# Row totals of the last graph layer summed by accumulating DMAs instead of by GpSimd

**Trace summary.** The page is one execution under the profiler, slowest core; times in us unless marked ns, Lnnn a source line. Parts: engine busy times, 40 slices in busy tenths (PEclk is TensorE's granted clock), DMA queues, the critical chain, the costliest instruction groups (busy, mean ns, idle before and its releaser), DMA issues.

```text
span 385.6 us, 7551 instructions
## 1 busy us (share of the span) xinstructions
PE 373.9 (97%) x2548; PEld 344.1 (89%) x2548; DVE 341.0 (88%) x774; ACT 249.0 (65%) x516; POOL 130.2 (34%) x140
## 2 busy tenths in 40 slices
PE   7999999999999999999999999999999999989884
PEld 5888889999999999999999998898888898989884
DVE  5899899899997698999899779989988998898993
ACT  3544599989778566787778796223432567357882
POOL 1282021101210152333233011035100499379992
PEclk9999999999999999999999999999999999999999
DMA  7996034334100001000000000000000000010011
GB/s 237 372 381 216 0 81 83 58 69 74 22 3 0 2 2 31 27 1 2 3 0 2 0 3 0 2 1 2 0 2 0 3 0 3 0 56 3 1 56 35
DMA packets 11789, 17.63 MB, mean 46 GB/s; under 512 B 842, under 2 KB 7390, under 8 KB 11752
## 3 DMA queue, kind: packets, MB, share of 16 engines
q1 hardware_dynamic: 9736, 12.96, 9.9%
q0 software_dynamic: 1472, 3.67, 5.1%
q10 hardware_dynamic: 544, 0.52, 0.4%
HBM read 12.10 MB, written 1.39 MB: 35 GB/s over the span
## 4 chain that ended last, share of the span: by engine, by line
PE 78%; issue 7%; POOL 7%; DVE 4%; ACT 2%; DMA 1%; DVEq 0%; POOLq 0%
PE ps L1693 11%; PE ps L1698 11%; PE ps L1694 11%; PE ps L358 8%; PE ps L360 8%; PE ps L359 8%; PE ps L1611 4%; PE ps L1923 3%; PE ps L1924 3%; POOL raw_a L532 3%; POOL raw_b L532 2%; PE ps L1572 2%; PE ps L1988 1%; DMA x_sb<-in_x_dram 1%; ACT p_lo L884 1%
## 5 line engine op out<-in xcount | busy, mean ns | idle before, releaser
L1693 PE MATMUL ps<-v_hi,p_hi 128*128 128x258 f32 (+3 forms) x242 | 64.1, 296 | 0.2 <-DVE x_sb L1036 0.2
L1694 PE MATMUL ps<-v_lo,p_hi 128*128 128x258 f32 (+3 forms) x242 | 61.0, 282 | 0.0
L1693 PEld LDWEIGHTS ps<-v_hi,p_hi 128*128 128x128 f32 (+3 forms) x242 | 44.6, 184 | 2.1 <-issue 0.8
L1694 PEld LDWEIGHTS ps<-v_lo,p_hi 128*128 128x128 f32 (+3 forms) x242 | 44.8, 185 | 0.6
L425 POOL TENSOR_TENSOR mr_all<-mr_all,mhalf 128x4 f32<-128x4 f32 (+1 forms) x12 | 13.3, 1112 | 84.4 <-DVE mr_all L931 84.4
L1698 PE MATMUL ps<-v_hi,p_lo 128*128 128x258 f32 (+3 forms) x242 | 40.0, 283 | 0.0
L482 POOL TENSOR_TENSOR mid_lo<-adjT_sb,mid_hi 128x512 fp32r<-128x512 f32 (+2 forms) x16 | 22.4, 1401 | 49.9 <-ACT mid_hi L728 49.9
L1018 DVE TENSOR_TENSOR s_sb<-s_sb,ps 128x512 f32<-128x512 f32 (+3 forms) x63 | 38.4, 611 | 0.8 <-PE ps L1680 0.7
L1698 PEld LDWEIGHTS ps<-v_hi,p_lo 128*128 128x128 f32 (+3 forms) x242 | 32.5, 185 | 0.4 <-DVE p_lo L1220 0.4
L1693 PE MATMUL ps<-big_hi,mid_hi 128*128 128x258 f32 (+3 forms) x121 | 31.7, 294 | 0.0
L1980 PE MATMUL ps<-big_hi,p_lo 128*128 128x256 f32 (+3 forms) x121 | 30.9, 287 | 0.3 <-ACT p_lo L884 0.3
(11 more groups left out here) (271 smaller groups left out, 1201.0 us busy)
## 6 DMA issues: line engine op xcount, KB each, us to landing
adjT_sb<-in_adjT_dram SPq DMA_DIRECT2D x1, 2816.0 KB, 16.6
adjT_sb<-in_adjT_dram SPq DMA_DIRECT2D x3, 768.0 KB, 9.8
adjT_sb<-in_adjT_dram SPq DMA_DIRECT2D x1, 1815.0 KB, 21.5
counts<-nz POOLq DMA_DIRECT2D x5, 338.5 KB, 3.6
counts<-nz_more POOLq DMA_DIRECT2D x5, 338.5 KB, 3.7
out_dram<-x_sb SPq DMA_DIRECT2D x10, 128.0 KB
x_sb<-in_x_dram SPq DMA_DIRECT2D x2, 256.0 KB, 3.6
x_sb<-in_x_dram SPq DMA_DIRECT2D x1, 512.0 KB, 4.2
```

The source lines that it names most:

```text
L1693: pe.matmul(out_ap, left_[0][0:k, n % RING, mine], right_[0][0:k, j, 0:cols_], start=(j == 0), stop=False)
L1694: pe.matmul(out_ap, left_[0][0:k, n % RING, mine], right_[1][0:k, j, 0:cols_], start=False, stop=False)
```

**Starting point.**

| what | value |
|---|---|
| time, median of 3 runs | 387.6 us (387.42 to 388.06) |
| the profiled execution's own time | 387.52 us |
| its span | 385.6 us |
| PE busy | 373.9 us (97%) |
| DVE busy | 341.0 us (88%) |
| ACT busy | 249.0 us (65%) |
| GpSimd (POOL) busy | 130.2 us (34%) |
| granted TensorE clock | 0.999 |

**Computes.**

```python
def _L3_gnn_ref(x, S, W, U):
    S = S + jnp.eye(n, dtype=S.dtype)
    h = x @ W
    scores = h @ U @ h.T
    mask = S > 0
    scores = jnp.where(mask, scores, -jnp.inf)
    att = jax.nn.softmax(scores, axis=-1)
    att = att * mask.astype(att.dtype)
    S_tilde = S * att
    return S_tilde @ h
...
x = x + _L3_gnn_ref(layernorm_relu(x), adj, L3_gnn_W, L3_gnn_U)
```

**Change tried.** Each group gets two running totals, one for its even and one for its odd tiles (`raw_a`, `raw_b` for groups 0 and 2, the no longer used `wa_hi`, `wa_lo` for group 1). SP begins them by copying tiles 0 and 1 of the group into them by DMA. From tile 2 on GpSimd issues a DMA with `accum_op=add` for each tile, which waits until both copies and the DMA ahead of it on the same total have landed. Only tiles 31 and 32, the last two of all, are added by GpSimd itself. DVE, before it overwrites a slot, waits for that slot's DMA; TensorE sums both totals of a group into the same column, `add_up(0)` and `add_up(1)` one step later than before. Some semaphores are merged to make room for the new ones (not all shown).

```diff
-        totals = [t[:, :, :].rearrange("p c n -> p (c n)")[:, 0:BANK] for t in (raw_a, raw_b)]
+        totals = [f(t[:, :, :]) if k in (2, 3) else t[:, :, :] for k, t in enumerate((raw_a, raw_b, wa_hi, wa_lo))]
+        totals = [t.rearrange("p c n -> p (c n)")[:, 0:BANK] for t in totals]
...
+        def total(gi, j):
+            return totals[(gi % 2) * 2 + j % 2][0:rows(j), 0:CW[gi]]
+
+        def summed_by_dma(gi, j):
+            return (5 - j % 2) * gi + max(j // 2 - 1, 0)
...
-            for b in range(NB):
+            def total_copies(gi):
+
+                if gi == 1:
+                    sp.wait_ge(t_mm[1], 2 * NG)
+                if gi == 2:
+                    sp.wait_ge(tot_mm, 1)
+                for j in range(2):
+                    sp.wait_ge(pf[1], NB * gi + j + 1)
+                    sp.dma_start(total(gi, j), slot3(NB * gi + j)).then_inc(tot_copy, 16)
+
+            def send(b):
+
                 sp.wait_ge(x_add[3], b + 1)
                 sp.dma_start(out[b * P:b * P + rows(b), :], x_sb[0:rows(b), b, :]).then_inc(out_sent, 16)
+
+            total_copies(0)
+            total_copies(1)
+            for b in blocks(0):
+                send(b)
+            total_copies(2)
+            for b in range(PER, NB):
+                send(b)
...
             def add_total(n):
 
                 gi, j = n // NB, n % NB
+                if j < 2:
+                    return
                 pool.wait_ge(pf[1], n + 1)
-                r = totals[gi % 2][0:rows(j), 0:CW[gi]]
-                if j == 1:
-                    wait(pool, tot_mm, gi - 1)
-                    pool.tensor_tensor(r, slot3(n - 1), slot3(n), ALU.add).then_inc(tot_add, 1)
-                elif j > 1:
-                    pool.wait_ge(tot_add, 10 * gi + j - 1)
-                    pool.tensor_tensor(r, r, slot3(n), ALU.add).then_inc(tot_add, 1)
+                pool.wait_ge(tot_copy, 32 * (gi + 1))
+                wait(pool, tot_dma[j % 2], 16 * summed_by_dma(gi, j))
+                if n < NT - 2:
+                    pool.dma_start(total(gi, j), slot3(n), accum_op=ALU.add).then_inc(tot_dma[j % 2], 16)
+                else:
+                    pool.tensor_tensor(total(gi, j), total(gi, j), slot3(n), ALU.add).then_inc(tot_add, 1)
...
                     dve.wait_ge(w_set, k + 1)
-                    wait(dve, tot_add, 10 * (k // NB) + max(k % NB, 1))
+                    if k % NB < 2:
+                        dve.wait_ge(tot_copy, 32 * (k // NB + 1))
+                    else:
+                        dve.wait_ge(tot_dma[k % NB % 2], 16 * summed_by_dma(k // NB, k % NB) + 16)
...
-                if s == 24:
+                if s == 25:
                     totals_inverse(0)
                     for b in blocks(0):
                         out3(b)
-                if s == 37:
+                if s == 38:
                     totals_inverse(1)
...
             def add_up(gi):
 
-                pe.wait_ge(tot_add, 10 * (gi + 1))
+                for p in range(2):
+                    pe.wait_ge(tot_dma[p], 16 * (summed_by_dma(gi, 10 - p) + (gi < 2)))
+                if gi == 2:
+                    pe.wait_ge(tot_add, 2)
                 if gi:
                     pe.wait_ge(rinv_set[1], gi)
                 for b in blocks(gi):
                     k = b % PER
-                    ins = pe.matmul(ps[0:rows(b), TOTALS_BANK, D + k:D + k + 1],
-                                    totals[gi % 2][:, k * P:k * P + rows(b)], ones[:, 0:1], start=True, stop=True)
+                    for p in range(2):
+                        ins = pe.matmul(ps[0:rows(b), TOTALS_BANK, D + k:D + k + 1],
+                                        total(gi, p)[:, k * P:k * P + rows(b)], ones[:, 0:1], start=(p == 0), stop=(p == 1))
                 ins.then_inc(tot_mm, 1)
...
+                if s == 25:
+                    add_up(0)
...
                 for n in tiles_at(s, 3):
                     aggregate3(n)
-                    if n == NB - 1:
-                        add_up(0)
-                    if n == 2 * NB - 1:
+                    if n == 2 * NB:
                         add_up(1)
```

More of the change, by code:

```diff
@@ L303, in graph_layers_kernel @@
         x_in, a_in = sems("x_in", NG), sems("a_in", 6)
-        out_sent, pads_set, consts_set, prep_v = sem("out_sent"), sem("pads_set"), sem("consts_set"), sem("prep_v")
+        out_sent, pads_set, prep_v = sem("out_sent"), sem("pads_set"), sem("prep_v")
         gq_mm, col_mm, uw_mm, gram_mm = (sem(n) for n in ("gq_mm", "col_mm", "uw_mm", "gram_mm"))
@@ L322, in graph_layers_kernel @@
             sem(n) for n in ("g_mm", "ghi", "glo", "h_mm", "h1hi", "h1lo", "sx_set"))
-        left_mm, left_set, half_add, row_hi, row_lo = (sem(n) for n in ("left_mm", "left_set", "half_add", "row_hi", "row_lo"))
+        left_mm, left_set, row_hi, row_lo = (sem(n) for n in ("left_mm", "left_set", "row_hi", "row_lo"))
         right_set, el_set, el_eps = sem("right_set"), sem("el_set"), sem("el_eps")
@@ L326, in graph_layers_kernel @@
         masked, ramp_done, e_hi, e_f, e_lo = (sem(n) for n in ("masked", "ramp_done", "e_hi", "e_f", "e_lo"))
-        zz_set, zz_max, t2_set, ez_set, al_set, ral_set, t2_scaled = (
-            sem(n) for n in ("zz_set", "zz_max", "t2_set", "ez_set", "al_set", "ral_set", "t2_scaled"))
-        rs_set, rsi_set, sal_set, joined, th_set = (sem(n) for n in ("rs_set", "rsi_set", "sal_set", "joined", "th_set"))
+        zz_set, zz_max, t2_set, ez_set, ral_set, t2_scaled = (
+            sem(n) for n in ("zz_set", "zz_max", "t2_set", "ez_set", "ral_set", "t2_scaled"))
+        share_step, joined, th_set = (sem(n) for n in ("share_step", "joined", "th_set"))
         p2_mm, h2hi, h2lo, mask2, agg2 = (sem(n) for n in ("p2_mm", "h2hi", "h2lo", "mask2", "agg2"))
@@ L333, in graph_layers_kernel @@
         eye_add, w_set, tot_add, tot_mm, last_sum = (sem(n) for n in ("eye_add", "w_set", "tot_add", "tot_mm", "last_sum"))
+        tot_copy, tot_dma = sem("tot_copy"), sems("tot_dma", 2)
         w_own, w_copied = sem("w_own"), sem("w_copied")
@@ L417, in _ @@
             pool.wait_ge(pads_set, 1)
-            pool.memset(mhalf[:, :], -0.5).then_inc(consts_set, 1)
-            pool.wait_ge(consts_set, 1)
+            pool.memset(mhalf[:, :], -0.5).then_inc(pads_set, 1)
+            pool.wait_ge(pads_set, 2)
             def norm(layer, gi):
@@ L443, in _ @@
             pool.wait_ge(row_in, 16)
-            pool.tensor_scalar(bv_row, bv_row, 0.5, None, ALU.add).then_inc(half_add, 1)
-            pool.wait_ge(half_add, 1)
+            pool.tensor_scalar(bv_row, bv_row, 0.5, None, ALU.add).then_inc(bv_add, 1)
+            pool.wait_ge(bv_add, 1)
             for b in range(NB):
@@ L755, in scale_b @@
             def scale_b(gi):
-                act.wait_ge(ral_set, gi + 1)
+                act.wait_ge(ral_set, 2 * gi + 2)
                 for b in blocks(gi):
@@ L1028, in add_out @@
                 dve.wait_ge(agg[0], NB * (gi + 1))
-                dve.wait_ge(bv_add, NB)
+                dve.wait_ge(bv_add, NB + 1)
                 b0, b1 = blocks(gi)[0], last_of(gi)
@@ L1235, in gates @@
                 dve.wait_ge(ez_set, gi + 1)
-                dve.tensor_scalar(ez[:, b0:b1, :], ez[:, b0:b1, :], 1.0, None, ALU.add).then_inc(al_set, 1)
-                dve.wait_ge(al_set, gi + 1)
+                dve.tensor_scalar(ez[:, b0:b1, :], ez[:, b0:b1, :], 1.0, None, ALU.add).then_inc(ral_set, 1)
+                dve.wait_ge(ral_set, 2 * gi + 1)
                 dve.reciprocal(ral[:, b0:b1, :], ez[:, b0:b1, :]).then_inc(ral_set, 1)
@@ L1245, in join @@
                 banks = slice(XA_BANKS[0], XA_BANKS[0] + b1 - b0)
[L1246 to L1252, removed]
+                dve.tensor_tensor(rs1[:, b0:b1], ps[:, banks, D], e_left[:, b0:b1], ALU.add).then_inc(share_step, 1)
+                dve.wait_ge(share_step, 3 * gi + 1)
+                dve.reciprocal(rsi[:, b0:b1], rs1[:, b0:b1]).then_inc(share_step, 1)
+                dve.wait_ge(share_step, 3 * gi + 2)
+                dve.wait_ge(ral_set, 2 * gi + 2)
+                dve.tensor_tensor(sal[:, b0:b1], ral[:, b0:b1, 0], rsi[:, b0:b1], ALU.mult).then_inc(share_step, 1)
+                dve.wait_ge(share_step, 3 * gi + 3)
                 for b in blocks(gi):
```

**Forecast.** The prediction took GpSimd to set the pace from 345 to 355 us, with three engines almost level from 315 to 325. From 387.6 us it took 2.7 won and added 1.4 lost: 386.3 us, range 384.2 to 389.0.

**Outcome.** The edit cost 1.2% of the run time.

| | time, us | span of the profiled execution | granted clock |
|---|---|---|---|
| before | 387.4 (387.34 to 388.06, 6 runs) | 385.6 | 0.999 |
| changed | 392.72 (390.81 to 393.04, 6 runs) | 390.8 | 0.987 |

The change made the kernel slower: the medians are 5.3 us apart, and the ratio over all executions is 1.0121 (95% interval 1.0106 to 1.0136), that is 4.7 us. The six times of the changed kernel lie in two groups, two at 390.8 to 391.0 and four at 392.7 to 393.0; the profiled execution took 392.72 us.

The account below looks back on a forecast made before the run.

Parts of the forecast that it names:

- the side that was given 0.29: Whole kernel: the outcome that the change makes it slower, by more than 0.2%, chance 0.29.
- Step 1: Stretch of some 16 us up to 361 us: relieving GpSimd recovers DVE's idle share of about a tenth, 1.7 us.
- Step 2: DVE's multiply of 1.83 us at 360.55: stretched by GpSimd's overlapping adds, 1.0 us of it credited as won.
- Step 3: Last group: four DMAs at about 3.1 us each, last add ends at 380.0 against 378.90, 0.8 of that 1.1 slack.
- The slower way that was considered: Last group: four DMAs at 3.7 us, last add near 382.4, only 1 us won upstream: 389.3 us; slower given 0.29.
- Step 4: Last group: waits for landings hold back GpSimd's multiplies of tiles 29 and 32, behind them in its queue: 0.8 us.

**Why the prediction of 386.3 us was wrong.**

The forecast was a kernel 1.3 us faster: 2.7 us won by relieving GpSimd ahead of the last group, 1.4 us lost in it to waits for DMAs. The time was 392.72 us, outside the range of 384.2 to 389.0 and on the side that was given 0.29.

**The main cause.** The tiles come in three groups of eleven. In the last group, each running total is a chain of accumulating DMAs, each of which may only be issued when the one ahead has landed (its data have arrived), and the tiles follow faster than DMAs land. With the last group alone summed by DMAs, and everything else as before, the kernel took 390.91 us against 387.47 (ratio 1.0096, 1.0081 to 1.0112). With the last group alone given back to GpSimd it took 387.63 us (ratio 0.9995, 0.9984 to 1.0007). So the loss sits in the last group's DMAs; that it is their chain, and what stands behind it in GpSimd's queue, is read from the traces, and no run kept the DMAs and broke the chain. In the two profiled executions the 5.2 us of longer span split up like this: GpSimd's last add ends at 382.78 instead of 378.90 (3.9 us), the first column sum (TensorE's product with ones over a running total) starts 1.55 us behind it instead of 0.77 (0.8 us), and from there to the end it is 6.47 instead of 5.93 us (0.5 us). The 1.55 us are not a wait for the add: PE was still working off, at the lower clock, the tiles whose products had come late.

Against the prediction's own terms, most of the miss of 6.4 us is the chain, 3.7 us longer than it was priced. Then come 1.8 us that were not won ahead of it and the 1.55 us between the last add and the column sums, where 0.8 us was allowed for late multiplies.

**Step 1: relieving GpSimd wins 1.7 us between 345 and 361 us. This step failed.** The prediction took DVE's idle tenth as what could be won, with GpSimd at 10.00 of 10 us. PE stood at 10.00 too. After the change GpSimd is busy for 8.71 us and waits for exponentials, PE is still at 10.00, and the exponential of tile 20 comes at 358.02 instead of 357.55, later and not earlier. PE also had new work: the column sums of group 0, now 16 instead of 8 records, take 1.70 us until the next matmul instead of 0.81. PE's idle time a little further on is 0.49 us, behind DVE's output of a block, where before it was 1.01 us behind DVE's low part of a product. The 0.9 us more of work less the 0.5 us of idle time comes near the 0.47 us by which tile 20 is late; no run shows that it is the cause.

**Step 2: DVE's multiply of 1.83 us is stretched by GpSimd's adds, 1.0 us of it comes back. This held.** With the adds gone it takes 0.68 us. Where only the last group was summed by DMAs, so that GpSimd's adds still stood beside this multiply, it took 1.75 us; where groups 0 and 1 were summed by DMAs and only the last by GpSimd, 0.68. The Trainium skill, "GPSIMD Engine Reference", Specifications, says that DVE instructions with two SBUF inputs contend with GpSimd for its SBUF interfaces. The traces agree: DVE's subtraction with one input in PSUM takes 0.68 us at 512 columns both beside adds and without them. Not every multiply is stretched as much: the 330 columns wide ones of the last group took 0.49 to 1.11 us in the kernel before and 0.49 to 0.50 in the changed one.

Both steps together gave 0.9 us in the profiled execution (tile 23's exponential at 362.66 instead of 363.55), not 2.7, and with the last group summed by GpSimd again only four of ten executions show it (386.3 to 386.6 us, the others 387.5 to 388.1).

**Step 3: four DMAs at 3.1 us, so the last add ends 1.1 us late. The mechanism was right, the size was not.** The last group's chain is one copy, four DMAs on the even running total, each issued when the one ahead has landed, and GpSimd's last add. From the end of tile 23's exponential to the end of the last add the prediction counted 16.0 us; it took 19.7 (363.12 to 382.78). Counted from issue to issue, the links are 3.11 us for the copy, then 3.69, 5.41, 3.45 and 3.08 for the four DMAs, and 0.89 for the add. Two things were missing. Behind each landing some time passes before GpSimd's next issue begins (0.5 to 0.7 us where the next issue waited for it), so that a link is about 3.5 us though these four landings have a median of 2.9. And one landing took 4.86 us. A slow one is no exception: the same tile's link was 4.5 us in two other executions of kernels with all groups on DMAs and 5.4 us in a third, and where only the last group was summed by DMAs it was 3.48, but the link behind it 4.24. The slower way that was considered, 3.7 us for each of the four DMAs, makes a chain of 18.4 us and comes near the usual link, though only by luck: its 3.7 was a landing, not a landing and what stands behind it. Its 389.3 us is still 3.4 us short.

The slow landing does not simply add its 1.9 us. Between the profiled executions of the kernel with only the last group on DMAs and of the changed one (390.83 and 392.72 us) the ends of the last add are 0.7 us apart. The rest of the difference lies behind it: the column sums start 0.25 us behind the add in the one, where PE was idle for 1.54 us in front of tile 29 and its clock stayed at 1.00, and 1.55 us in the other, where PE was idle for 3.65 us and the clock was 0.50 behind that.

The Trainium skill, "DMA: Bandwidth & Descriptors", Anatomy of one DMA, fits a DMA from GpSimd as 2.0 us plus its bytes over 436 GB/s, by which 165 KB would take an estimated 2.4 us; the accumulating ones of the last group took 2.9 to 4.9 us, with a median of 2.9 on the even running total and 3.9 on the odd one, and the measurement decides.

**Step 4: waits for landings hold the multiplies of tiles 29 and 32 back by 0.8 us. Far too small.** GpSimd's multiplies of tiles 29 and 32 stand behind DMA issues or adds that wait for a landing. Tile 29's multiply stands behind the issue of tile 28's DMA in GpSimd's queue. It started at 375.93, 4.2 us after its exponential had ended, and PE was idle for 3.65 us in front of it. Its wait set the path of this execution: from there PE had work without a break until the column sums. Taking it out of that place did not help: with the multiplies of tiles 29 and 32 moved ahead the kernel took 392.97 us (median of 4), and in the profiled execution PE waited 2.61 us in front of tile 32 and 0.91 us for the last add instead.

**Not in the sum: PE's clock.** Behind the idle 3.7 us the granted clock is 0.50 (1.2 GHz) from 377.6 to 383.5. With matmuls of no use put into the idle time it stayed at 1.00 there, and the way from the last add to the column sums shrank from 1.55 to 0.9 us. The times (392.41 against 392.72 us) do not separate that from nothing: the extra matmuls themselves kept PE from tiles that were ready, and in that kernel's profiled execution the clock fell at another place, 341.6 to 345. The clock is seen more plainly with the two multiplies moved ahead: there the column sums started at 381.74, 2.6 us earlier than in the changed kernel (384.33), but the clock was 0.50 under them, they took 2.20 instead of 1.08 us, and the span was only 1.2 us shorter.

**A slip.** The prediction spoke of 24 issues; there are 25.

**What stays open.** Whether more running totals, and so a chain with fewer links, would take the loss away was not tried. Why one landing takes 4.86 us is not settled. Holding the stores of four output blocks back left it as it was (5.43 us from issue to issue), and in its last microsecond the 16 DMA engines are busy only for one to two engines' worth. The Trainium skill, "DMA: Bandwidth & Descriptors", Latency and other measured facts, reports two of the engines as usually slower, with contention at GpSimd's descriptor rings as a best guess; which engine lagged is not seen in any run here. Nor is it settled what puts the executions of the changed kernel in two groups 2 us apart (two at 390.8 to 391.0, four at 392.7 to 393.0; only one of the slower ones has a trace), nor what takes the early groups' 0.9 us away in six of ten executions when only the last group is back on GpSimd: putting group 0's column sums back to their old step took that kernel from 387.63 to 387.32 us, which is within what the comparison can tell apart.

**What to carry to other kernels.**

A chain of DMAs that wait for each other must be priced from issue to issue, not by the landing alone, and compared with the pace at which the data arrive in the very stage: here about 3.5 us for two tiles was enough where two tiles took 4.6 to 5 us (groups 0 and 1), and not where two took 2.9 (the last group). An in-order queue that waits for a landing passes the wait on to everything behind it, so look at what stands there. An engine at 10.00 of 10 us need not be the limit when another engine shows the same number. And work that comes late can cost TensorE twice, as it did here: once as idle time and once by the lower clock behind it.

**What the runs showed of the hardware that was not expected.**

- Accumulating DMAs of 165 KB between on-chip buffers, issued by GpSimd, landed in 2.9 to 4.9 us. One that waited for another followed 3.4 to 3.7 us after it when the landing took 2.9, and 4.2 to 5.4 us after it when the landing took 3.7 to 4.9.
- In two profiled executions PE's granted clock fell to 0.50 from 341.6 to 345, behind a run of column sums of one column each and 0.5 us of idle time. In three others, with the same program up to there, it stayed at 1.00.
- Behind 3.65 us of idle time the granted clock was 0.50. It was so too behind waits of 2.61 and 0.91 us, and stayed at 1.00 behind waits of 1.54 and 1.33 us.
- A DVE multiply with both inputs in SBUF took 1.83 and 1.75 us beside GpSimd's adds and 0.68 without.
